# GpSimd computes the second norm's variance and reciprocal root ahead of the other tile's normalised input

## The chip, the cores and the metric

The kernel runs on one core of one Trainium2 chip. The metric is device time in microseconds (us) of one execution, lower is better.

## The reference

A batch of 16 sequences of 256 steps and 256 features goes through a gated linear recurrence with cross attention to a context, and then through a feed-forward block whose activations and weights are quantised:

```python
def step(carry, xs):                      # 256 steps, one after the other
    r, state = carry
    qt, kt, vt = xs                       # qt = layernorm(x), kt = vt = context
    r = decay * r + kt * vt
    retained = (qt * r).reshape(B, D)
    inp = retained @ Wi.T + bi
    gate = jax.nn.sigmoid(inp @ Wg.T + bg)
    blended = gate * state + (1.0 - gate) * inp
    state = jnp.tanh(blended @ A.T + inp @ Bm.T)
    out = state @ Wo.T + bo
    return ((r, state), out)

x = x + recurrence(layernorm(x), context)
n = layernorm(x)                          # the second norm
gate = silu(bitlinear(n, w_gate))         # bitlinear: rows rounded to 8 bits, weights to -1, 0, 1
x = x + bitlinear(gate * bitlinear(n, w_up), w_down)
```

The only part that can't be done for many steps at once is `state`: each step needs the one before it.

## The kernel before

A tile is 8 time steps of all 16 sequences, which makes 128 rows; there are 32 tiles. The program is a software pipeline written out by hand: every engine runs a loop over phases `p` from -3 to 36, and in one phase it does a fixed list of small pieces for several tiles at once. Tile p is in its recurrence (its steps 0 to 5 in phase p, its steps 6 and 7 early in phase p + 1), tile p + 1 gets its input, gate and candidate, tile p + 2 is normalised (`xn`), tile p - 1 gets its residual sum `x2` and its second norm (`y`), and tiles p - 2 to p - 5 are in the feed-forward block. Each engine takes its list in order; a semaphore wait at the head of one piece holds everything behind it on that engine. There is no scheduler.

One step s of the recurrence for tile p is a loop over engines:

- ScalarE makes the state from the sums in PSUM (`new_state`, L363).
- VectorE and GpSimd both read that state. VectorE multiplies it by the gate and rounds to float16 (`kept_high`, L606, into `kept_hi`). GpSimd makes the same product in float32 (`kept_full`, L222, into `kept`) and subtracts the rounded part (`kept_low`, L230, into `kept_lo`, which needs `kept` and `kept_hi`).
- TensorE multiplies A by the high part and then by the low part (`hi_products` and `lo_products`, both L855), eight small matmuls each. After the low part the next state can be made.

In step 3 alone VectorE does `kept` and `kept_lo` as well (its own rows of L222 and L230), since GpSimd is busy with a long instruction there. Between the two halves of a step and between steps TensorE has other products in its list (L885, L898, L905, L939, L950, L960, L975, L989).

The pieces around the change are these. The first norm of tile p + 2 is `norm_stats`, `norm_mean` (VectorE, L617 and L625 into `mv1`), `variance` and `reciprocal_root` (GpSimd, L292 and L299 into `rstd1`) and `input_normed` (GpSimd, L308, a 128x256 tile into `xn`, which TensorE transposes in `turn_xn`, L950). The second norm of tile p - 1 is the same on `x2`: `norm_stats` and `norm_mean` on VectorE (into `mv2`), `variance` and `reciprocal_root` on GpSimd (into `rstd2`), and then `normed` on VectorE (L688, into `y`). Behind `normed`, VectorE has the `kept_high` of step 4, the largest value and the step size of `y` (L695, L702, L710), `candidate` (L663), the `kept_high` of step 5 and `y_rounded` (L717). VectorE's own list around the place is:

```python
kept_high(p, 2); norm_stats(p + 3, 1); norm_stats(p - 1, 2); norm_mean(p - 1, 2); down_step(p - 3)
kept_high(p, 3); kept_full(dve, nc.vector, p, 3); kept_low(dve, nc.vector, p, 3)
up_quarter(p - 2, 0); normed(p - 1)       # the next phase's list begins with step 4
```

During the first phases VectorE also rounds and clamps the feed-forward weights (L586 and L589, 128x1024 each).

Of the kernel before, what the change touches and what calls it, by code (L numbers as in the profile page):

```python
# [54 lines left out]
def gated_recurrence_ffn(nc, x, ctx_t, wi, bi, wg, bg, a, bm, wo, bo, decay, w_gate, w_up, w_down, out):  # L55
    with ExitStack() as stack:
# [133 lines left out]
        def active(tile):  # L190
            return 0 <= tile < TILES

        def after(eng, semaphore, tile, each=1):

            if tile >= 0:
                eng.wait_ge(semaphore, (tile + 1) * each)

        def after_load(eng, ring_of_sems, tile):
            if tile >= 0:
                n = len(ring_of_sems)  # L200
                eng.wait_ge(ring_of_sems[tile % n], 16 * (tile // n + 1))

        def state_before(eng, tile, s):
            if s == 0:
                after(eng, state_done[LAST], tile - 1)
                return state[(tile - 1) % 2][:, :, LAST, :]
            after(eng, state_done[s - 1], tile)
            return state[tile % 2][:, :, s - 1, :]

        def steps_taken(tile, s):  # L210

            return active(tile) and (tile, s) != (0, 0)
# [4 lines left out]
        def kept_full(eng, ops, tile, s):  # L217
            if not steps_taken(tile, s):
                return
            if s == 0:  # L220
                after(eng, scaled_gate_done, tile)
            ops.tensor_tensor(kept[:, :, :], state_before(eng, tile, s), scaled_gate[tile % 2][:, :, s, :],  # L222
                              ALU.mult).then_inc(kept_done[s], 1)

        def kept_low(eng, ops, tile, s):
            if not steps_taken(tile, s):
                return
            after_step(eng, kept_done, tile, s)
            after_step(eng, hi_done, tile, s)
            ops.tensor_tensor(kept_lo[:, :, :], kept[:, :, :], kept_hi[:, :, :], ALU.subtract).then_inc(lo_done[s], 1)  # L230
# [54 lines left out]
        @block.gpsimd  # L285
        def _(pool):
            def variance(tile, n):
                if not active(tile):
                    return
                after(pool, mv_done[n - 1], tile)  # L290
                after(pool, xn_done if n == 1 else y_done, tile - 1)
                nc.gpsimd.tensor_tensor(var[n - 1][:, :], mv[n - 1][:, 1:2], eps[:, :],  # L292
                                        ALU.add).then_inc(var_done[n - 1], 1)

            def reciprocal_root(tile, n):
                if not active(tile):
                    return
                after(pool, var_done[n - 1], tile)
                nc.gpsimd.tensor_tensor(rstd[n - 1][:, :], var[n - 1][:, :], minus_half[:, :],  # L299
                                        ALU.pow).then_inc(rstd_done[n - 1], 1)  # L300

            def input_normed(tile):
                if not active(tile):
                    return
                after_load(pool, x_loaded, tile)
                after(pool, rstd_done[0], tile)
                after(pool, xn_t_done, tile - 1)
                nc.gpsimd.tensor_scalar(xn[:, :], x_in[tile % RING][:, :], mv[0][:, 0:1], rstd[0][:, :], ALU.subtract,  # L308
                                        ALU.mult).then_inc(xn_done, 1)

            def add_bias(tile):
                if not active(tile):
                    return
                after_load(pool, res_loaded, tile)
                if tile == 0:
                    pool.wait_ge(small_w, 48)
                r = x_res[tile % RING]
                nc.gpsimd.tensor_tensor(r[:, :], r[:, :], bo_sb[:, :], ALU.add).then_inc(bo_added, 1)

            nc.gpsimd.memset(minus_half[:, :], -0.5)  # L320
            nc.gpsimd.memset(eps[:, :], LN_EPS)
            nc.gpsimd.memset(ones[:, :], 1.0).then_inc(pool_const, 1)
            nc.gpsimd.memset(ident[:, :], 0.0).then_inc(ident_zero, 1)
            pool.wait_ge(ident_zero, 1)
            nc.gpsimd.affine_select(out=ident[:, :], in_=ident[:, :], compare_op=ALU.not_equal, fill=1.0, base=0,
                                    pattern=[[-1, P]], channel_multiplier=1).then_inc(ident_zero, 1)
            pool.wait_ge(ident_zero, 2)
            nc.gpsimd.tensor_copy(ident_f16[:, :], ident[:, :]).then_inc(ident_done, 1)
            pool.wait_ge(pool_const, 1)
            for p in range(FIRST_PHASE, END_PHASE):  # L330
                kept_full(pool, nc.gpsimd, p - 1, 6)
                kept_low(pool, nc.gpsimd, p - 1, 6)
                add_bias(p + 1)
                kept_full(pool, nc.gpsimd, p - 1, 7)
                kept_low(pool, nc.gpsimd, p - 1, 7)
                variance(p + 2, 1)
                kept_full(pool, nc.gpsimd, p, 0)
                kept_low(pool, nc.gpsimd, p, 0)
                reciprocal_root(p + 2, 1)
                kept_full(pool, nc.gpsimd, p, 1)  # L340
                kept_low(pool, nc.gpsimd, p, 1)
                kept_full(pool, nc.gpsimd, p, 2)
                kept_low(pool, nc.gpsimd, p, 2)
                input_normed(p + 2)
                variance(p - 1, 2)
                reciprocal_root(p - 1, 2)
                kept_full(pool, nc.gpsimd, p, 4)
                kept_low(pool, nc.gpsimd, p, 4)
                kept_full(pool, nc.gpsimd, p, 5)
                kept_low(pool, nc.gpsimd, p, 5)  # L350
# [754 lines left out]
```

## Time and profile before

| | |
|---|---|
| time, median of 3 runs | 420.98 us (419.08 to 421.14) |
| the profiled execution, its own time | 421.4 us |
| its span (first to last instruction) | 419.5 us |
| mean granted TensorE clock over the span | 0.94 |
| busy: TensorE matmul / weight load | 378.9 us (90%) / 333.9 us (80%) |
| busy: VectorE | 340.9 us (81%) |
| busy: ScalarE | 260.6 us (62%) |
| busy: GpSimd | 223.4 us (53%) |

In the profile's rows PE is TensorE's matmuls, PEld its weight loads, DVE is VectorE, ACT is ScalarE and POOL is GpSimd. The granted clock is a share of TensorE's full 2.4 GHz. Matmuls are pipelined, so that a row's time of a PE group holds its drain as well, and spans on POOL are rough; starts are the better measure there. The 1.9 us between the profiled execution's own time and its span lie outside the instructions.

### The profile page before, as it was taken

Reading aid. Unit: us, or ns where it says so; the run is one execution under the profiler, and the core shown is the slowest. Engines: PE = TensorE matmul, PEld = TensorE weight load, DVE = VectorE, ACT = ScalarE, POOL = GpSimd, SP = SyncE. Lnnn points to the kernel's source line nnn. Section 1 sums busy time; section 2 is a strip of 40 time slices with the busy share of each in tenths; the row PEclk is TensorE's granted clock in tenths of the full one; section 3 lists DMA queues with packets and bytes.
Section 4 is the critical chain, followed back from the end, with each engine's and each line's share of the span. In section 5 each row is a group of like instructions: output and inputs, shape, how many; then the busy total and the mean of one; then the engine's idle time right before and its main releaser. Section 6 shows DMA issues by size and latency. Waiting matters only on the chain.

```text
span 419.5 us, 16403 instructions
## 1 busy us (share of the span) xinstructions
PE 378.9 (90%) x5790; PEld 333.9 (80%) x5880; DVE 340.9 (81%) x1316; ACT 260.6 (62%) x694; POOL 223.4 (53%) x648
## 2 busy tenths in 40 slices
PE   1378999999999999999999999999999999998853
PEld 1377888888889888888888988888888888886421
DVE  4256678888998888888988898898888888888671
ACT  2436556676666666677667666666667766765532
POOL 3155566666555665655566655566656556643200
PEclk9856599999999999999999999999999999999865
DMA  8800112223242334342322232233333422113222
GB/s 265 348 27 2 40 41 63 56 63 75 48 73 65 80 77 78 78 79 77 79 69 63 52 80 63 64 78 77 78 77 79 78 52 42 36 32 41 55 47 63
DMA packets 54033, 30.82 MB, mean 73 GB/s; under 512 B 36416, under 2 KB 52928, under 8 KB 53568
## 3 DMA queue, kind: packets, MB, share of 16 engines
q1 hardware_dynamic: 53376, 28.72, 28.7%
q8 instruction: 47, 0.77, 0.8%
q10 hardware_dynamic: 576, 1.05, 0.8%
q14 instruction: 34, 0.28, 0.2%
HBM read 17.17 MB, written 4.19 MB: 51 GB/s over the span
## 4 chain that ended last, share of the span: by engine, by line
PE 78%; DVE 5%; issue 5%; POOL 3%; ACT 2%; DMA 1%; another core or an unknown queue 1%; POOLq 0%; DVEq 0%; ACTq 0%
PE z_bank L855 28%; PE z_bank L905 14%; PE front L885 7%; PE z_bank L939 7%; PE down_bank L989 6%; PE front L898 6%; PE u_bank L975 4%; PE g_bank L975 3%; PE front L950 2%; ACT state L363 1%; PE g_bank L960 1%; POOL xn L308 1%; POOL kept_lo L230 1%; DMA hq_t<-hq 1%
## 5 line engine op out<-in xcount | busy, mean ns | idle before, releaser
L363 ACT ACTIVATE state<-z_bank 128x32 f32<-128x32 f32 x256 | 50.5, 197 | 109.5 <-PE z_bank L855 105.8
L222 POOL TENSOR_TENSOR kept<-state,scaled_gate 128x32 f32<-128x32 f32 x223 | 57.8, 259 | 109.4 <-ACT state L363 108.2
L855 PEld LDWEIGHTS z_bank<-kept_hi,a_part 128*128 128x128 f16 x2040 | 82.0, 97 | 29.0 <-DVE kept_hi L606 14.2
L855 PE MATMUL z_bank<-kept_hi,a_part 128*128 128x16 f16 x2040 | 90.2, 170 | 5.7 <-DVE kept_hi L606 3.0
L855 PE MATMUL z_bank<-kept_lo,a_part 128*128 128x16 f16 x2040 | 90.8, 171 | 3.1 <-DVE kept_lo L230 1.2
L855 PEld LDWEIGHTS z_bank<-kept_lo,a_part 128*128 128x128 f16 x2040 | 68.8, 96 | 12.0 <-POOL kept_lo L230 1.6
L230 POOL TENSOR_TENSOR kept_lo<-kept,kept_hi 128x32 f16<-128x32 f32 x223 | 57.6, 258 | 38.2 <-DVE kept_hi L606 27.1
L989 PE MATMUL down_bank<-w_q,hq_t 128*128 128x256 bf16 x256 | 59.4, 287 | 6.5 <-DVE x_out L796 3.3
L606 DVE TENSOR_TENSOR kept_hi<-state,scaled_gate 128x32 f16<-128x32 f32 x255 | 48.6, 191 | 20.0 <-ACT state L363 17.6
L438 ACT ACTIVATE silu<-g_bank,gu_step 128x512 f32<-128x512 f32 x64 | 44.0, 687 | 17.0 <-remote 13.3
L739 DVE TENSOR_TENSOR h<-silu,u_bank 128x256 f32<-128x256 f32 x128 | 52.9, 415 | 1.4 <-issue 0.8
L747 DVE TENSOR_REDUCE h_max<-h 128x1 f32<-128x256 f32 x128 | 52.1, 410 | 0.1
L885 PE MATMUL front<-ret,wi_sb 128*128 128x128 f32 x256 | 40.6, 285 | 4.8 <-DVE ret L653 2.9
L905 PE MATMUL z_bank<-inp,bm_sb 128*128 128x128 f32 x256 | 41.2, 285 | 1.5
L905 PE MATMUL z_bank<-cand,a_sb 128*128 128x128 f32 x256 | 42.3, 290 | 0.1
L898 PE MATMUL front<-inp,wg_sb 128*128 128x128 f32 x256 | 41.8, 289 | 0.6 <-ACT inp L376 0.4
L898 PEld LDWEIGHTS front<-inp,wg_sb 128*128 128x128 f32 x256 | 40.2, 202 | 2.3 <-issue 0.6
L905 PEld LDWEIGHTS z_bank<-inp,bm_sb 128*128 128x128 f32 x256 | 40.1, 201 | 2.2
L885 PEld LDWEIGHTS front<-ret,wi_sb 128*128 128x128 f32 x256 | 37.3, 199 | 4.2 <-issue 3.0
L308 POOL TENSOR_SCALAR xn<-x_in,mv,rstd 128x256 f32<-128x256 f32 x32 | 40.1, 1254 | 0.6 <-issue 0.4
L446 ACT ACTIVATE h_round<-h,h_scale 128x1024 f32<-128x1024 f32 x32 | 36.5, 1141 | 3.1 <-DVE h_scale L777 3.1
L905 PEld LDWEIGHTS z_bank<-cand,a_sb 128*128 128x128 f32 x256 | 37.4, 199 | 1.1
(88 smaller groups left out, 709.1 us busy)
## 6 DMA issues: line engine op xcount, KB each, us to landing
x_in<-x SPq DMA_DIRECT2D x32, 128.0 KB, 2.2
ctx_in<-ctx_t SPq DMA_DIRECT2D x32, 128.0 KB, 2.3
x_res<-x SPq DMA_DIRECT2D x32, 128.0 KB, 2.1
out<-x_out SPq DMA_DIRECT2D x32, 128.0 KB, 1.7
w_f<-w_gate SPq DMA_DIRECT2D x1, 1024.0 KB, 7.3
w_f<-w_up SPq DMA_DIRECT2D x1, 1024.0 KB, 9.3
w_f<-w_down SPq DMA_DIRECT2D x1, 1024.0 KB, 11.4
hq_t<-hq SPq DMA_TRANSPOSE x32, 3.1
```

Of the source, the lines that this page charges most:

```text
L222: ops.tensor_tensor(kept[:, :, :], state_before(eng, tile, s), scaled_gate[tile % 2][:, :, s, :], ALU.mult).then_inc(kept_done[s], 1)
L230: ops.tensor_tensor(kept_lo[:, :, :], kept[:, :, :], kept_hi[:, :, :], ALU.subtract).then_inc(lo_done[s], 1)
L308: nc.gpsimd.tensor_scalar(xn[:, :], x_in[tile % RING][:, :], mv[0][:, 0:1], rstd[0][:, :], ALU.subtract, ALU.mult).then_inc(xn_done, 1)
L363: nc.scalar.activation(state[tile % 2][:, :, s, :], z[tile % 2][:, :, s, :], ACT.Tanh, scale=z_scale).then_inc(state_done[s], 1)
L606: nc.vector.tensor_tensor(kept_hi[:, :, :], state_before(dve, tile, s), scaled_gate[tile % 2][:, :, s, :], ALU.mult).then_inc(hi_done[s], 1)
L739: nc.vector.tensor_tensor(h[:, quarter], silu[:, quarter], u_bank[n][:, at:at + QUARTER], ALU.mult).then_inc(up_done[q], 1)
L747: nc.vector.tensor_reduce(h_max[:, q:q + 1], h[:, q * QUARTER:(q + 1) * QUARTER], AX.X, ALU.max, apply_absolute_value=True).then_inc(h_max ...
L855: last = nc.tensor.matmul(z[tile % 2][:, n, s, :], a_part[part][:, k, n * P:(n + 1) * P], kept_part[:, k, :], start=False, stop=True, skip ...
L885: last = nc.tensor.matmul(inp_ps[:, n, :], wi_sb[:, k, n * P:(n + 1) * P], moving[:, k, :], start=(k == 0), stop=(k == KB - 1))
L898: last = nc.tensor.matmul(gate_ps[:, n, :], wg_sb[:, k, n * P:(n + 1) * P], inp[:, k, :], start=(k == 0), stop=(k == KB - 1))
L905: return nc.tensor.matmul(z_bank[tile % 2][:, n * P:(n + 1) * P], weights[:, k, n * P:(n + 1) * P], moving[:, k, :], start=start, stop=Tru ...
L989: last = nc.tensor.matmul(down_ps, hq_tile[:, j, :], wdown_q[:, j, :], start=(j == 0), stop=(j == JB - 1))
```

## The change

In GpSimd's list the two pieces of the second norm of tile p - 1 move ahead of `xn` of tile p + 2. Nothing else is edited.

```diff
@@ -341,9 +341,9 @@
                 kept_low(pool, nc.gpsimd, p, 1)
                 kept_full(pool, nc.gpsimd, p, 2)
                 kept_low(pool, nc.gpsimd, p, 2)
-                input_normed(p + 2)
                 variance(p - 1, 2)
                 reciprocal_root(p - 1, 2)
+                input_normed(p + 2)
                 kept_full(pool, nc.gpsimd, p, 4)
                 kept_low(pool, nc.gpsimd, p, 4)
                 kept_full(pool, nc.gpsimd, p, 5)
```

How the instructions stand on GpSimd in a phase in the middle of the program, from step 2 to step 5, before (the brackets give the semaphores that an instruction waits for; `mv_done1` is the second norm's `mv2`, `state_done3` the state of step 3, `hi_done4` the high part of step 4):

```order
L222 TENSOR_TENSOR kept<-state0,scaled_gate0 128x32 [waits state_done1]
L230 TENSOR_TENSOR kept_lo<-kept,kept_hi 128x32 [waits hi_done2,kept_done2]
L308 TENSOR_SCALAR xn<-x_in0,mv1,rstd1 128x256 [waits xn_t_done,rstd_done0,x_loaded0]
L292 TENSOR_TENSOR var2<-mv2,eps 128x1 [waits y_done,mv_done1]
L299 TENSOR_TENSOR rstd2<-var2,minus_half 128x1 [waits var_done1]
L222 TENSOR_TENSOR kept<-state0,scaled_gate0 128x32 [waits state_done3]
L230 TENSOR_TENSOR kept_lo<-kept,kept_hi 128x32 [waits hi_done4,kept_done4]
L222 TENSOR_TENSOR kept<-state0,scaled_gate0 128x32 [waits state_done4]
```

And the same place on GpSimd with the change:

```order
L222 TENSOR_TENSOR kept<-state0,scaled_gate0 128x32 [waits state_done1]
L230 TENSOR_TENSOR kept_lo<-kept,kept_hi 128x32 [waits hi_done2,kept_done2]
L292 TENSOR_TENSOR var2<-mv2,eps 128x1 [waits y_done,mv_done1]
L299 TENSOR_TENSOR rstd2<-var2,minus_half 128x1 [waits var_done1]
L308 TENSOR_SCALAR xn<-x_in0,mv1,rstd1 128x256 [waits xn_t_done,rstd_done0,x_loaded0]
L222 TENSOR_TENSOR kept<-state0,scaled_gate0 128x32 [waits state_done3]
L230 TENSOR_TENSOR kept_lo<-kept,kept_hi 128x32 [waits hi_done4,kept_done4]
L222 TENSOR_TENSOR kept<-state0,scaled_gate0 128x32 [waits state_done4]
```

The two 128x1 instructions went ahead of the 128x256 one, and with them their wait on `mv_done1`; both orders have the `kept` and `kept_lo` of step 4 behind the three.

VectorE's order is the same before and with the change. This is the place in it where `mv2` is made and `rstd2` is waited for (`rstd_done1`), up to the high part of step 4:

```order
L625 BN_AGGR mv2<-stats2 128x2 [waits var_done1,y_done,stats_done1]
L787 TENSOR_SCALAR d_step1<-h_clip,w_mean 128x1 [waits out_done,h_clip_done]
L606 TENSOR_TENSOR kept_hi<-state0,scaled_gate0 128x32 [waits state_done2]
L222 TENSOR_TENSOR kept<-state0,scaled_gate0 128x32 [waits state_done2]
L230 TENSOR_TENSOR kept_lo<-kept,kept_hi 128x32 [waits hi_done3,kept_done3]
L739 TENSOR_TENSOR h<-silu,u_bank0 128x256 [waits h_round_done,silu_done0,u_done0]
L688 TENSOR_SCALAR y<-x23,mv2,rstd2 128x256 [waits y_round_done,rstd_done1]
L606 TENSOR_TENSOR kept_hi<-state0,scaled_gate0 128x32 [waits state_done3]
```

Nothing moved here; `mv2` stands five instructions ahead of `y`, which stands directly ahead of the high part of step 4.

## Rows read from the trace of the kernel before

**Rows 1.** The page: clock in 40 slices, and shares of the last chain.
```profile
PEclk9856599999999999999999999999999999999865
...
PE 78%; DVE 5%; issue 5%; POOL 3%; ACT 2%; DMA 1%; another core or an unknown queue 1%; POOLq 0%; DVEq 0%; ACTq 0%
```

**Rows 2.** The chain that ended last, around step 4 (start us, us, what).
```profile
207.02 0.67 PE z_bank L905 x6
...
208.03 0.03 issue
```

**Rows 3.** Timeline of GpSimd, one phase, steps 2 to 5 (start, us, instruction, [idle before]).
```profile
204.82 0.24 POOL L230 TENSOR_TENSOR kept_lo<-kept,kept_hi 128x32 f16<-128x32 f32 x1 [0.19 <-DVE kept_hi L606]
205.04 1.22 POOL L308 TENSOR_SCALAR xn<-x_in,mv,rstd 128x256 f32<-128x256 f32 x1
206.24 0.19 POOL L292 TENSOR_TENSOR var<-mv,eps 128x1 f32<-128x1 f32 x1
206.51 0.56 POOL L299 TENSOR_TENSOR rstd<-var,minus_half 128x1 f32<-128x1 f32 x1
207.03 0.25 POOL L222 TENSOR_TENSOR kept<-state,scaled_gate 128x32 f32<-128x32 f32 x1
207.76 0.25 POOL L230 TENSOR_TENSOR kept_lo<-kept,kept_hi 128x32 f16<-128x32 f32 x1 [0.48 <-DVE kept_hi L606]
208.73 0.26 POOL L222 TENSOR_TENSOR kept<-state,scaled_gate 128x32 f32<-128x32 f32 x1 [0.72 <-ACT state L363]
209.07 0.24 POOL L230 TENSOR_TENSOR kept_lo<-kept,kept_hi 128x32 f16<-128x32 f32 x1
```

**Rows 4.** Timeline of VectorE, the same phase.
```profile
205.37 0.18 DVE L625 BATCH_NORM_AGGREGATE mv<-stats 128x2 f32<-128x6 f32 x1
...
206.18 0.42 DVE L739 TENSOR_TENSOR h<-silu,u_bank 128x256 f32<-128x256 f32 x1
...
207.10 0.42 DVE L688 TENSOR_SCALAR y<-x,mv,rstd 128x256 f32<-128x256 f32 x1 [0.50 <-POOL rstd L299]
207.43 0.18 DVE L606 TENSOR_TENSOR kept_hi<-state,scaled_gate 128x32 f16<-128x32 f32 x1
...
210.02 0.19 DVE L606 TENSOR_TENSOR kept_hi<-state,scaled_gate 128x32 f16<-128x32 f32 x1 [0.22 <-ACT state L363]
```

**Rows 5.** Timeline of TensorE's weight loads, the same phase: steps 4 and 5.
```profile
207.67 0.27 PEld L855 LDWEIGHTS z_bank<-kept_hi,a_part 128*128 128x128 f16 x8 [0.18 <-DVE kept_hi L606]
...
208.06 0.27 PEld L855 LDWEIGHTS z_bank<-kept_lo,a_part 128*128 128x128 f16 x8
...
209.04 0.36 PEld L855 LDWEIGHTS z_bank<-kept_hi,a_part 128*128 128x128 f16 x8
```

**Rows 6.** Timeline of ScalarE, the same phase: the state of step 3.
```profile
206.71 0.20 ACT L363 ACTIVATE state<-z_bank 128x32 f32<-128x32 f32 x1
```

**Rows 7.** All waits, in total: engine line <- waited for: us, times, longest.
```profile
DVE y L688 <- POOL rstd L299: 15.4, 30, 0.8
```

**Rows 8.** Timeline of phase 30, which has no xn: VectorE and GpSimd.
```profile
375.16 0.18 DVE L625 BATCH_NORM_AGGREGATE mv<-stats 128x2 f32<-128x6 f32 x1
...
375.42 0.19 POOL L292 TENSOR_TENSOR var<-mv,eps 128x1 f32<-128x1 f32 x1 [0.27 <-DVE mv L625]
```

**Rows 9.** Timeline of phase 3, GpSimd and VectorE.
```profile
69.12 1.22 POOL L308 TENSOR_SCALAR xn<-x_in,mv,rstd 128x256 f32<-128x256 f32 x1
...
69.40 0.18 DVE L625 BATCH_NORM_AGGREGATE mv<-stats 128x2 f32<-128x6 f32 x1
```

**Rows 10.** Timeline of phase 29, the last with both norms.
```profile
363.80 0.18 DVE L625 BATCH_NORM_AGGREGATE mv<-stats 128x2 f32<-128x6 f32 x1
363.80 1.23 POOL L308 TENSOR_SCALAR xn<-x_in,mv,rstd 128x256 f32<-128x256 f32 x1
```

**Rows 11.** Timeline of phase 1: xn while VectorE clamps weights.
```profile
45.53 1.64 POOL L308 TENSOR_SCALAR xn<-x_in,mv,rstd 128x256 f32<-128x256 f32 x1 [0.24 <-issue]
...
46.23 0.68 DVE L589 TENSOR_SCALAR w_f<-w_f 128x1024 f32<-128x1024 f32 x1
```

## The prediction

> **What bounds the kernel now.** I read the page first. The last chain is 78% TensorE, and the granted clock stands at 9 tenths or more in nearly all slices behind the start [rows 1]. So the time is TensorE's list plus whatever holds it up. I then followed the chain through one phase in the middle, and the phases there repeat: `xn` starts every 11.28 us or so. The chain goes from one TensorE piece to the next, with stops of a few hundredths of a us. One is the 0.03 us ahead of the low products of step 4 [rows 2]. A second stop is hidden in that view. The products L905 are charged until 207.69, drain included, and the weight loads for step 4's high products show an idle time of 0.18 us in front of them, released by `kept_hi` [rows 2, 5]. The reader should see that step 4 is the one step of the phase where TensorE waits for what GpSimd did, by two ways.
>
> The first way goes over VectorE. `rstd` starts at 206.51, takes 0.56, and `y` starts at 207.10 after an idle time of 0.50 [rows 3, 4]. That wait comes 30 times and sums to 15.4 us [rows 7]. `kept_hi` of step 4 stands right behind `y` and starts at 207.43, though its state was ready at 206.91 [rows 4, 6]. So the high products start late, at 207.67 [rows 5].
>
> The second way is GpSimd's own. Behind `rstd` stands `kept` of step 4, at 207.03. Then `kept_lo` idles 0.48 us for `kept_hi`, starts at 207.76, ends at 208.01, and 0.05 us later the loads of the low products start [rows 3, 5]. The state of step 4 needs those. The question is what happens to both ways.
>
> **The change, part by part.** Nothing is added or removed: three instructions of GpSimd are permuted in 29 phases (p = 1 to 29, where both tiles exist), and no DMA is issued by any of them.
>
> *The wait that moves.* Before, `var` started at 206.24, long after its input: `mv` starts at 205.37 and ends at 205.55 [rows 3, 4]. Now `var` is next behind `kept_lo` of step 2, and GpSimd gets there at 205.04, where `xn` starts today [rows 3]. It must wait for `mv`. Phase 30 shows that case: `mv` starts at 375.16 and `var` at 375.42, 0.26 later [rows 8]. Here that puts `var` at 205.63. GpSimd idles 0.59 us where it had work. Queued behind the waiting instruction are `rstd`, `xn`, and `kept` and `kept_lo` of step 4.
>
> *GpSimd's new times*, with the distances between starts of today [rows 3]: `var` to `rstd` 0.27, `rstd` to the next 0.52, `xn` to the next 1.20. That gives `rstd` at 205.90, `xn` at 206.42, `kept` at 207.62. It was 207.03, so it is 0.59 later.
>
> *VectorE.* `rstd` is done at 205.90 + 0.56 = 206.46. The idle time of 0.50 ahead of `y` then goes: VectorE is free at 206.60 (`h` ends there [rows 4]), and `y` runs from 206.60 to 207.02. `kept_hi` of step 4 waits for its state alone (206.91) and starts at about 207.03, 0.40 earlier. The high products start at about 207.67 - 0.18 = 207.49.
>
> *The low part.* The next distance, `kept` to an unhindered `kept_lo`, is 209.07 - 208.73 = 0.34 [rows 3]. So `kept_lo` starts at 207.62 + 0.34 = 207.96 where it was 207.76, and the low products are 0.20 us late. The high products being early buys nothing: the list behind them begins with the low ones, and TensorE would stand for about half a us there. What is late next is the state of step 4, then step 5, and so the whole rest of the phase. I find no later wait that doesn't itself hang on a state: VectorE's own idle time at step 6 is 0.22, for a state [rows 4], and the loads of step 5 follow at 209.04 without a wait [rows 5].
>
> *Xn meets y.* Before, `xn` ran beside small products of VectorE; now `y` (206.60 to 207.02) lies wholly inside `xn` (206.42 to 207.64). No row has these two together. The nearest is phase 1: a `xn` with a weight clamp of VectorE inside took 1.64 instead of 1.22, 0.42 more, while the clamp took 0.68 [rows 3, 11]. Both are VectorE instructions with one tile in and one out. The bounds for `y` are zero (the short one is absorbed) and, by time, 0.42 x 0.42 / 0.68 = 0.26. By elements, 256 against 1024, it is 0.105; I take that, since it lies between and a fixed part of either instruction should hold nobody. It lands on `kept`, and with it on `kept_lo`, one for one.
>
> The Trainium skill (SBUF — State Buffer, section "Who interferes with whom") puts it differently: of a GpSimd instruction and a VectorE one in a two-port mode, the one that started first keeps the shared ports and the other fully blocks. Phase 1 speaks against that in this kernel: `xn` started first, and it was `xn` that became longer, not the clamp behind it [rows 11]. By the rule `y` would be held to the end of `xn`, which is the third rival below.
>
> *Xn itself later.* It ends at about 207.75 instead of 206.26. Its reader is the transpose L950, which stands on TensorE behind step 4's low products, at 208.06 and later [rows 5]. Nothing.
>
> *The other phases.* In phases 5 to 28, 24 of them, `mv` starts 0.33 behind today's `xn`, as in the rows above; I checked each. In phases 2 to 4 it starts 0.28 behind [rows 9]: 0.05 less, so 0.15 each. In phase 29 both start at 363.80 [rows 10]; the whole delay of `kept` is then 0.26, about what its `kept_lo` can bear, so zero. Phase 1 is alike in this (`mv` 0.02 behind) and zero too.
>
> *Sum:* 24 x 0.20 + 3 x 0.15 = 5.3 us for the wait, and 27 x 0.105 = 2.8 us for `y` inside `xn`. Together 8.1 us. The profiled execution took 421.4 us, so 429.5; it stood 0.4 above the median, so 429.1 us against 420.98, or 1.9% slower. With the bounds of the second term it is 420.98 + 5.3 = 426.3 at the low end and 420.98 + 5.3 + 27 x 0.26 = 433.3 at the high one.
>
> **The rivals.**
>
> 1. *Faster.* The wait ahead of `y` goes and nothing replaces it. That needs `mv` early: `kept_lo` is back at its time of today when `mv` starts 0.20 us earlier against `xn`'s present start, 0.30 with the second term. VectorE would have to carry the 0.50 us that it gains at `y` round the whole phase into `mv`. Then TensorE gets back its 0.18 and 0.03 per phase: 27 x 0.21 = 5.7 us, giving 415.3 us. For it: VectorE is 81% busy. Against it: VectorE idles for a state at step 6 [rows 4], so that an earlier `y` is only a longer idle time there. Chance 0.05.
>
> 2. *No change.* The delay at step 4 is real, but something between it and the next phase gives it back, since the steps differ in slack. Then 421.0 us. Against it: each such place that I found moves with a state. Chance 0.08.
>
> 3. *Y is held by xn.* GpSimd keeps VectorE out until `xn` ends at 207.64 and `y` starts only then; `kept_hi`, 0.33 behind it [rows 4], starts at 207.97 instead of 207.43. The high and low products are 0.54 late: 27 x 0.54 = 14.6, giving 435.6 us. Against it: phase 1 [rows 11]. Chance 0.06.
>
> That the change doesn't do what it says is excluded by the two orders of GpSimd.
>
> **How the numbers follow.** The forecast, 426.3 to 433.3 with its likeliest value 429.1, has 0.81. The range of 424.8 to 433.0 leaves out rival 1, rival 2 and rival 3 (0.19 together), and reaches below the forecast's low end by the 1 to 1.5 us that separate runs of one kernel here. A measurement of this kernel can tell about 0.5%, 2.1 us, from no change. Slower by more than that are the forecast and rival 3: 0.87. Within it is rival 2: 0.08. Faster is rival 1: 0.05.
>
> **What would show each step.** In the changed profile GpSimd's `var` should show an idle time for `mv` of nearly 0.6 us in some 27 phases. VectorE's `y` should have no wait for `rstd`, and `kept_hi` of step 4 should start right behind its state. `kept_lo` of step 4 should follow `kept` by 0.34 with no idle time. TensorE's weight loads should show a new wait of 0.4 to 0.5 us for GpSimd's `kept_lo`, once a phase, 11 to 14 us in all, and less for `kept_hi`. `xn` should take about 1.3 us, and phases should be some 0.3 us longer than 11.28. I am wrong if `mv` comes early enough that `var` doesn't wait, if `xn` stays at 1.22 (then 426.3), if `y` takes over 1 us (rival 3), or if the phase keeps its length although step 4 is late.

## The result, and the profile after

The changed kernel takes 431.66 us in the median (430.99 to 432.29), against 421.06 us for the kernel before in the same comparison. The ratio is 1.0262, with a 95% interval of 1.0228 to 1.0297: slower by 2.6%, some 11 us. The profiled execution took 431.89 us, and its span is 430.0 us, 10.5 more than before.

The page of the changed kernel, clock and shares of the last chain; beside [rows 1], the clock is all but the same and the chain is another:

```profile
PEclk9767699999999999999999999999999999999685
...
DVE 31%; issue 18%; POOL 17%; PE 16%; ACT 7%; another core or an unknown queue 3%; DVEq 1%; DMA 1%; POOLq 0%; ACTq 0%
```

TensorE's share went from 78% to 16%. The chain now runs through VectorE and GpSimd. The totals of all waits of the changed kernel name the new waits (engine line <- waited for: us, times, longest):

```profile
DVE kept_hi L606 <- ACT state L363: 39.5, 84, 1.1
POOL var L292 <- DVE mv L625: 24.0, 35, 4.9
PEld z_bank L855 <- POOL kept_lo L230: 22.6, 37, 0.8
PE z_bank L855 <- POOL kept_lo L230: 18.7, 31, 0.7
...
PEld z_bank L855 <- DVE kept_hi L606: 9.0, 36, 0.6
```

VectorE's wait for `rstd`, 15.4 us in total [rows 7], is down to a single one of 0.5. GpSimd waits for `mv`, and TensorE waits for GpSimd's `kept_lo`. The timeline of one phase of the changed kernel, around step 4, answers to [rows 3 to 6] (start, us, instruction, [idle before]):

```profile
210.19 0.24 POOL L230 TENSOR_TENSOR kept_lo<-kept,kept_hi 128x32 f16<-128x32 f32 x1 [0.19 <-DVE kept_hi L606]
...
210.75 0.18 DVE L625 BATCH_NORM_AGGREGATE mv<-stats 128x2 f32<-128x6 f32 x1
...
211.01 0.19 POOL L292 TENSOR_TENSOR var<-mv,eps 128x1 f32<-128x1 f32 x1 [0.57 <-DVE mv L625]
...
211.28 0.55 POOL L299 TENSOR_TENSOR rstd<-var,minus_half 128x1 f32<-128x1 f32 x1
...
211.82 1.22 POOL L308 TENSOR_SCALAR xn<-x_in,mv,rstd 128x256 f32<-128x256 f32 x1
...
211.89 0.62 DVE L688 TENSOR_SCALAR y<-x,mv,rstd 128x256 f32<-128x256 f32 x1
...
212.43 0.18 DVE L606 TENSOR_TENSOR kept_hi<-state,scaled_gate 128x32 f16<-128x32 f32 x1
...
212.79 0.36 PEld L855 LDWEIGHTS z_bank<-kept_hi,a_part 128*128 128x128 f16 x8
212.84 0.42 ACT L406 ACTIVATE fresh<-gate 128x256 f32<-128x256 f32 x1
...
213.01 0.25 POOL L222 TENSOR_TENSOR kept<-state,scaled_gate 128x32 f32<-128x32 f32 x1
...
213.30 0.43 DVE L663 TENSOR_TENSOR cand<-fresh,inp 128x256 f32<-128x256 f32 x1
213.34 0.48 POOL L230 TENSOR_TENSOR kept_lo<-kept,kept_hi 128x32 f16<-128x32 f32 x1
213.88 0.26 PEld L855 LDWEIGHTS z_bank<-kept_lo,a_part 128*128 128x128 f16 x8 [0.73 <-POOL kept_lo L230]
```

Read from the top: `var` idles 0.57 us for `mv` and starts 0.26 us after it. `rstd`, `xn`, `kept` and `kept_lo` follow at distances of 0.27, 0.54, 1.19 and 0.33, within 0.02 us of those before. `y` starts without a wait, and the loads of the high products have none either. Then comes something that [rows 3] don't have: `kept_lo` takes 0.48 us instead of 0.24 or 0.25, and it starts 0.04 us after `cand` (L663). The low products wait 0.73 us for it. `cand` was not there before. In the trace of the kernel before it started at 208.30, with `y` late, well behind a `kept_lo` of 207.76 to 208.01:

```profile
208.30 0.42 DVE L663 TENSOR_TENSOR cand<-fresh,inp 128x256 f32<-128x256 f32 x1
```

With `y` early it starts as soon as its input `fresh` is done (212.84 + 0.42). VectorE's own list would allow it at about the same moment: `y_scale` (L710), directly ahead of it, starts at 213.19, and the distance of 0.11 us from there to `cand` is that of the kernel before (208.19 to 208.30).

The changed kernel's own trace holds a phase in which `cand` happens to be late (start, us, instruction):

```profile
272.12 0.24 POOL L230 TENSOR_TENSOR kept_lo<-kept,kept_hi 128x32 f16<-128x32 f32 x1
...
272.43 0.43 DVE L663 TENSOR_TENSOR cand<-fresh,inp 128x256 f32<-128x256 f32 x1 [0.30 <-issue]
```

There `kept_lo` takes 0.24, and this phase is 11.49 us long, from the low products of step 4 in one phase to those in the next, where its neighbours are 11.73. The phase before the change was 11.28. So the 0.45 us seems to fall into 0.21 for the order and 0.24 for `cand`.

### The profile page after: what moved, and what is told of

It is laid out like the page before. It is cut to its first block, busy times and chain, and to the rows that moved or that the text cites. A ratio compares the mean times of both kernels' runs of the same rounds, so it can differ in the third digit from the quotient of the medians.

```text
span 430.0 us, 16403 instructions
## 1 busy us (share of the span) xinstructions
PE 371.5 (86%) x5790; PEld 331.2 (77%) x5880; DVE 345.4 (80%) x1316; ACT 260.5 (61%) x694; POOL 230.5 (54%) x648
## 4 chain that ended last, share of the span: by engine, by line
DVE 31%; issue 18%; POOL 17%; PE 16%; ACT 7%; another core or an unknown queue 3%; DVEq 1%; DMA 1%; POOLq 0%; ACTq 0%
PE z_bank L855 7%; POOL xn L308 6%; POOL kept_lo L230 4%; DVE stats L617 4%; ACT silu L438 4%; POOL rstd L299 4%; DVE ret L653 4%; DVE x_out L796 3%; DVE h L739 3%; PE z_bank L905 3%; DVE x L680 3%; DVE z_clamped L671 2%; DVE mv L625 2%; DVE h_max L747 2%
## 5 line engine op out<-in xcount | busy, mean ns | idle before, releaser
L855 PEld LDWEIGHTS z_bank<-kept_hi,a_part 128*128 128x128 f16 x2040 | 83.8, 97 | 23.9 <-DVE kept_hi L606 9.0
L230 POOL TENSOR_TENSOR kept_lo<-kept,kept_hi 128x32 f16<-128x32 f32 x223 | 63.8, 286 | 26.7 <-DVE kept_hi L606 13.2
L739 DVE TENSOR_TENSOR h<-silu,u_bank 128x256 f32<-128x256 f32 x128 | 52.9, 416 | 0.8 <-ACT h_round L446 0.6
L747 DVE TENSOR_REDUCE h_max<-h 128x1 f32<-128x256 f32 x128 | 52.1, 411 | 0.1
L898 PE MATMUL front<-inp,wg_sb 128*128 128x128 f32 x256 | 40.6, 283 | 0.6 <-ACT inp L376 0.4
L898 PEld LDWEIGHTS front<-inp,wg_sb 128*128 128x128 f32 x256 | 39.0, 196 | 2.3 <-issue 0.6
L975 PE MATMUL u_bank<-w_q,yq_t 128*128 128x512 bf16 x98 | 38.0, 398 | 0.1
```

The lines of the kernel that those rows point to most:

```text
L739: nc.vector.tensor_tensor(h[:, quarter], silu[:, quarter], u_bank[n][:, at:at + QUARTER], ALU.mult).then_inc(up_done[q], 1)
L747: nc.vector.tensor_reduce(h_max[:, q:q + 1], h[:, q * QUARTER:(q + 1) * QUARTER], AX.X, ALU.max, apply_absolute_value=True).then_inc(h_max ...
L855: last = nc.tensor.matmul(z[tile % 2][:, n, s, :], a_part[part][:, k, n * P:(n + 1) * P], kept_part[:, k, :], start=False, stop=True, skip ...
L898: last = nc.tensor.matmul(gate_ps[:, n, :], wg_sb[:, k, n * P:(n + 1) * P], inp[:, k, :], start=(k == 0), stop=(k == KB - 1))
```

## The experiments

**Theory A**, formed from these rows: the loss per phase is about 0.20 us because GpSimd's three instructions now start at `mv`, plus 0.24 us because `cand` of VectorE holds up `kept_lo` of GpSimd while it runs. **Theory B**: the second part has nothing to do with `cand`; `kept_lo` is long for another reason, and delays add up one for one.

**Cand moved away.** On VectorE, `max_quarter` (L747, the largest value of a 128x256 piece of `h`) goes ahead of `cand`. Here and below, `...` in a diff stands for lines left out:

```diff
+                max_quarter(p - 3, 0)
                 candidate(p)
...
                 y_rounded(dve, p - 2)
                 up_quarter(p - 3, 1)
-                max_quarter(p - 3, 0)
```

> The changed kernel with one move on VectorE: the 128x256 maximum (L747) goes ahead of cand (L663), so that cand starts some 0.35 us later and meets no kept_lo. Theory A (cand holds up GpSimd's kept_lo of step 4): kept_lo there takes 0.24 to 0.25 us instead of 0.48, the phase is 11.49 us instead of 11.73, and the time falls by 27 x 0.24 = 6.5 us from 431.7 to about 425. Theory B (kept_lo of step 4 is long for another reason, such as standing close behind xn): kept_lo stays at 0.48 and the time at 431 to 432.

Measured: 426.01 us, ratio 1.0107 (1.0084 to 1.0129). One phase of it:

```profile
208.76 1.23 POOL L308 TENSOR_SCALAR xn<-x_in,mv,rstd 128x256 f32<-128x256 f32 x1
...
208.84 0.62 DVE L688 TENSOR_SCALAR y<-x,mv,rstd 128x256 f32<-128x256 f32 x1
...
210.21 0.42 DVE L747 TENSOR_REDUCE h_max<-h 128x1 f32<-128x256 f32 x1
210.29 0.24 POOL L230 TENSOR_TENSOR kept_lo<-kept,kept_hi 128x32 f16<-128x32 f32 x1
210.55 0.41 DVE L663 TENSOR_TENSOR cand<-fresh,inp 128x256 f32<-128x256 f32 x1
210.58 0.26 PEld L855 LDWEIGHTS z_bank<-kept_lo,a_part 128*128 128x128 f16 x8 [0.49 <-POOL kept_lo L230]
```

`kept_lo` is 0.24 again, TensorE's wait 0.49 instead of 0.73, and the phase is 11.51. Theory A holds and B falls: `kept_lo` stands as close behind `xn` as it did. It also started while VectorE was 0.08 us into the maximum, which takes as long as `cand` but has one input, and it was not held. From here, about 1.1% of the loss is the order and 1.5% is `cand`.

**The same move on the kernel before**, as a control:

> The kernel before with the maximum ahead of cand, as the control of that move. There is no kept_lo under cand there, and VectorE has no idle time between y and the high part of step 5: cand ends 0.35 us later and kept_hi of step 5 with it, TensorE had 0.10 us of room, so 29 x 0.25 = 7.2 us more, about 428 us. If the move is good by itself it is 421 or less.

Measured: 426.59 us, ratio 1.0157 (1.0135 to 1.0179); the phase is 11.52. The move is a loss by itself, so the gain above came from getting `cand` out of the way. It was expected as lateness of `cand` alone, 0.25 a phase, and the 0.24 is there. The trace shows besides that GpSimd's `kept` of step 5 is held up (start, us, instruction):

```profile
211.85 0.42 DVE L663 TENSOR_TENSOR cand<-fresh,inp 128x256 f32<-128x256 f32 x1
211.97 0.40 POOL L222 TENSOR_TENSOR kept<-state,scaled_gate 128x32 f32<-128x32 f32 x1 [0.72 <-ACT state L363]
212.18 0.24 DVE L606 TENSOR_TENSOR kept_hi<-state,scaled_gate 128x32 f16<-128x32 f32 x1
```

`kept` takes 0.40 instead of 0.26 and ends 0.10 us after `cand`. The longer `kept` isn't what costs here: `kept_lo` behind it starts at 212.56, after an idle time of 0.19 for `kept_hi`, which stands behind `cand` on VectorE.

**Cand in two halves.** Same work and result, two instructions:

```diff
-                nc.vector.tensor_tensor(cand[:, :, :], fresh[:, :, :], inp[:, :, :], ALU.mult).then_inc(cand_done, 1)
+                nc.vector.tensor_tensor(cand[:, 0, :], fresh[:, 0, :], inp[:, 0, :], ALU.mult)
+                nc.vector.tensor_tensor(cand[:, 1, :], fresh[:, 1, :], inp[:, 1, :], ALU.mult).then_inc(cand_done, 1)
```

> The changed kernel with cand (L663, 128x256) made by two instructions of 128x128 each, same result. Theory A1 (GpSimd's kept_lo is held to the end of the VectorE instruction that is running): it is let go at the end of the first half, some 0.13 us earlier than now, takes about 0.34 us instead of 0.48, and the time falls by 27 x 0.13 = 3.5 us from 431.7 to about 428. Theory A2 (it is held as long as VectorE has such work one after the other): kept_lo stays at 0.48 or grows to 0.6, and the time stays at 431.7 or rises to 434.

Measured: 428.71 us, ratio 1.0216 (1.0185 to 1.0247). One phase of it:

```profile
201.46 0.29 DVE L663 TENSOR_TENSOR cand<-fresh,inp 128x128 f32<-128x128 f32 x1
201.51 0.35 POOL L230 TENSOR_TENSOR kept_lo<-kept,kept_hi 128x32 f16<-128x32 f32 x1
201.67 0.33 DVE L664 TENSOR_TENSOR cand<-fresh,inp 128x128 f32<-128x128 f32 x1
```

The first half ends at 201.75 and `kept_lo` at 201.86. In the whole `cand` it was 213.73 and 213.82. `kept_lo` ends some 0.10 us after the instruction that it met, and isn't held for as long as VectorE is at such work (A1, not A2). The phase is 11.60 instead of 11.73, which is the 0.13 expected. The interval of the ratio overlaps that of the changed kernel (1.0228 to 1.0297), so it is the trace that tells the two theories apart, and not the time.

**Mv earlier.** The second norm's statistics and mean go ahead of the first norm's statistics:

```diff
-                norm_stats(p + 3, 1)
                 norm_stats(p - 1, 2)
                 norm_mean(p - 1, 2)
+                norm_stats(p + 3, 1)
```

> The changed kernel with one move on VectorE: the second norm's statistics and mean go ahead of the first norm's statistics, so that mv of the second norm comes 0.34 us earlier. GpSimd's wait for mv falls from 0.57 to 0.23 us, kept and kept_lo of step 4 start 0.34 earlier. Theory A (0.20 us from the wait for mv plus 0.24 us from cand): kept_lo then ends ahead of cand, takes 0.25, and the low products start 0.58 us earlier; 27 x 0.58 = 15.7, about 416 us, below the kernel before. Theory B (the wait for mv alone moves): 27 x 0.34 = 9.2, about 422.5 us.

Measured: 416.93 us, ratio 0.9902 (0.9885 to 0.9919), faster than the kernel before. One phase of it:

```profile
213.97 0.18 DVE L625 BATCH_NORM_AGGREGATE mv<-stats 128x2 f32<-128x6 f32 x1
...
214.23 0.19 POOL L292 TENSOR_TENSOR var<-mv,eps 128x1 f32<-128x1 f32 x1 [0.24 <-DVE mv L625]
...
215.04 1.24 POOL L308 TENSOR_SCALAR xn<-x_in,mv,rstd 128x256 f32<-128x256 f32 x1
...
215.44 0.41 DVE L688 TENSOR_SCALAR y<-x,mv,rstd 128x256 f32<-128x256 f32 x1
...
216.59 0.24 POOL L230 TENSOR_TENSOR kept_lo<-kept,kept_hi 128x32 f16<-128x32 f32 x1
...
216.84 0.42 DVE L663 TENSOR_TENSOR cand<-fresh,inp 128x256 f32<-128x256 f32 x1
216.89 0.27 PEld L855 LDWEIGHTS z_bank<-kept_lo,a_part 128*128 128x128 f16 x8 [0.19 <-POOL kept_lo L230]
```

GpSimd's wait is 0.24 instead of 0.57, `kept_lo` ends just as `cand` starts, and TensorE waits 0.19 instead of 0.73. The phase is 11.19, 0.54 less than in the changed kernel for 0.33 less of waiting: both parts of theory A are in that number. A second run of the same kernel gave 417.38 us.

> The changed kernel with the second norm's statistics first, a second time and in more rounds, since it is the fastest version so far and the run with both moves on VectorE came out 0.4 of a hundredth above it in ratio, although its phase is as long (11.19 us). If the two are the same kernel in time, the ratio to the kernel before lies between 0.990 and 0.994; if the maximum ahead of cand costs something, it is 0.990 again.

Its ratio is 0.9930 (0.9906 to 0.9954); the two intervals overlap, and a gain of 0.7 to 1% is what can be said.

**The same order of the statistics on the kernel before:**

> The kernel before, with the same move of the statistics as in the run on the changed kernel, as its control. GpSimd's var stands behind xn there and mv is 0.7 us early already, so both theories expect no change: 421 us within 0.3%. A gain here would mean that the order of the statistics helps by itself.

Measured: 421.40 us, ratio 0.9986 (0.9971 to 1.0001): no change that can be told from noise. Of the two kernels, only the one in which GpSimd waits for `mv` gains.

**Both moves on the changed kernel:**

> The changed kernel with both moves on VectorE, the second norm's statistics first and the maximum ahead of cand. With the statistics first alone the trace shows kept_lo of step 4 at 0.24 us, ended as cand starts, so cand has nothing left to hold: 417 us, the same as with the statistics first alone, within 0.3%. If cand still cost something, 1 to 3 us less.

Measured: 417.30 us, ratio 0.9942 (0.9920 to 0.9964), with a phase of 11.19, the same as with the statistics first alone. `cand` starts 0.2 us after `kept_lo` has ended there, and it buys nothing more.

**Y behind the high part of step 4, on the kernel before.** This edit takes away the wait in front of `kept_hi` and leaves GpSimd alone:

```diff
                 kept_high(p - 1, 4)
                 prepare(p - 1, 4)
+                normed(p - 2)
                 y_largest(p - 2)
...
                 up_quarter(p - 2, 0)
-                normed(p - 1)
```

> The kernel before, GpSimd untouched, with y (L688) put behind the high part of step 4 on VectorE instead of ahead of it: the wait for rstd no longer stands in front of kept_hi. If the wait ahead of y cost TensorE time by kept_hi alone, kept_hi of step 4 starts 0.40 us earlier, the low products up to 0.24 us earlier, and 29 x 0.24 = 7.0 us are gained: 414.5 us. If VectorE has no slack behind y, cand ends no earlier and holds kept_hi of step 5 where it is, and no more than 0.05 us a phase is gained: about 420 us.

Measured: 419.09 us, ratio 0.9973 (0.9957 to 0.9989), the second of the two expectations. One phase of it, steps 4 and 5:

```profile
206.08 0.19 DVE L606 TENSOR_TENSOR kept_hi<-state,scaled_gate 128x32 f16<-128x32 f32 x1 [0.35 <-ACT state L363]
...
206.84 0.27 PEld L855 LDWEIGHTS z_bank<-kept_lo,a_part 128*128 128x128 f16 x8
...
207.44 0.42 DVE L663 TENSOR_TENSOR cand<-fresh,inp 128x256 f32<-128x256 f32 x1
207.52 0.45 POOL L222 TENSOR_TENSOR kept<-state,scaled_gate 128x32 f32<-128x32 f32 x1 [0.77 <-ACT state L363]
207.78 0.24 DVE L606 TENSOR_TENSOR kept_hi<-state,scaled_gate 128x32 f16<-128x32 f32 x1
```

Step 4 is early, and step 5 gives most of it back: `kept_hi` of step 5 stands behind `cand` on VectorE, and GpSimd's `kept`, held meanwhile (0.45 instead of 0.26), ends at 207.97, before that `kept_hi` does (207.78 + 0.24). The phase is 11.22, 0.06 less than before.

**Mv later, twice.** The first of these put `down_step` ahead of `norm_mean`:

> The changed kernel with down_step ahead of norm_mean of the second norm on VectorE: mv comes 0.10 us later. Theory A: kept_lo of step 4 starts 0.10 later but is let go when cand ends, at the same time as now, takes about 0.38, and the time stays at 431 to 432 us. Theory B (delays add up one for one): 27 x 0.10 = 2.7 us more, about 434.4 us.

Measured: 432.04 us, ratio 1.0256 (1.0239 to 1.0273). This tells nothing: `mv` waits for its statistics in either order, started 0.44 us behind them as without the move, and `var` waited the same 0.57 us. The second put `norm_mean` behind the high part of step 3:

```diff
-                norm_mean(p - 1, 2)
                 down_step(p - 3)
                 kept_high(p, 3)
                 prepare(p, 3)
+                norm_mean(p - 1, 2)
```

> The changed kernel with norm_mean of the second norm behind the high part of step 3 on VectorE (the run with down_step ahead of it had left mv where it was, since mv waits for its statistics): mv comes 0.48 us later, and step 3 some 0.10 later since its kept stands behind mv. Theory A: kept_lo of step 4 starts after cand has ended, takes 0.24 again, and the low products are 0.48 + 0.10 - 0.24 = 0.34 later than now; 27 x 0.34 = 9.2 us, about 441 us. Theory B (the two delays have nothing to do with each other): kept_lo stays at 0.48, the low products are 0.58 later, 15.7 us, about 447 us.

Measured: 448.37 us, ratio 1.0666 (1.0635 to 1.0696), near the number given to theory B. One phase of it:

```profile
208.41 0.55 POOL L299 TENSOR_TENSOR rstd<-var,minus_half 128x1 f32<-128x1 f32 x1
...
208.99 0.65 DVE L688 TENSOR_SCALAR y<-x,mv,rstd 128x256 f32<-128x256 f32 x1 [0.30 <-POOL rstd L299]
209.57 0.42 ACT L406 ACTIVATE fresh<-gate 128x256 f32<-128x256 f32 x1
...
210.43 0.42 DVE L663 TENSOR_TENSOR cand<-fresh,inp 128x256 f32<-128x256 f32 x1
210.48 0.48 POOL L230 TENSOR_TENSOR kept_lo<-kept,kept_hi 128x32 f16<-128x32 f32 x1
```

My expectation for theory A was wrong, and so was that for B: the phases grew by 0.49 (11.73 to 12.22), where A had 0.34 and B 0.58. That the whole comes near the number of B is chance, since phases 1 to 4 and 29 grew by more. I had `cand` stay where it was, tied to `fresh`. But with `mv` that late `y` waits for `rstd` again, and `cand`, with four instructions between it and `y`, moves with it: it starts 0.44 us after `fresh` is done. `kept_lo` hangs on the same `rstd` by way of `xn`, so the two meet again. The time doesn't tell A from B. One phase of this run does: there `cand` comes late (284.40), `kept_lo` (284.10) takes 0.24 again, and the phase is 11.99 long instead of 12.22. So do the two runs that changed `cand` alone.

## Why the prediction was right or wrong

- **The wait that moves** was right. `var` starts 0.26 us after `mv`; its idle time is 0.57 where 0.59 was worked out, and the distances from there to `kept_lo` came within 0.02. With `cand` out of the way the phase is 11.51, 0.23 above 11.28, where the sum had 0.20, and the kernel 1.1% above the one before, 4.5 us, where it had 5.3 (the ends of the program gave something back, see the sum below).
- **Y without its wait**, and the high products with none, was right. That this buys nothing was right too, since TensorE then waits for the low part.
- **Xn meets y** is the step that failed. It had 0.105 us a phase of longer `xn`, 2.8 us in all. `xn` stayed at 1.22. It was `y` that took longer, 0.62 instead of 0.41, and `kept_hi` behind it still came without holding TensorE. What stood in its place is `cand` on `kept_lo`, 0.24 us a phase. I had moved `y` forward in my own timetable and stopped there. The next long instruction behind it, `cand`, moved forward as well, up to its other input, which was ready at 0.08 us ahead of the new start of `kept_lo`. Laying the two new timetables side by side down to there would have shown the meeting, and one row of the kernel before, a `kept` of 0.46 under a late `cand` (shown in the last section), its price. The prediction's own sign came too: with `xn` at 1.22 the time was to be 426.3, and it was 431.66. I had also written that kept_lo "should follow kept by 0.34 with no idle time", which it does: what grew was its duration, which I had not questioned.
- **What ran beside xn before** was read too narrowly. It was not only small products: the second norm's statistics, a 128x256 instruction of VectorE, ran from 204.93 for 0.40 us, over the start of `xn`, and `xn` took its usual 1.22.
- **The sum**: 8.1 us were forecast and 10.6 measured (431.66 - 421.06). Its first term, the order, was 5.3 and is about 4.5 (0.0107 of 421); the second was 2.8 and is about 6.5 (1.0262 - 1.0107 = 0.0155 of 421), from another mechanism. The sum left out the ends of the program: in the two profiled executions the stretch from step 4 of phase 1 to step 4 of phase 29 grew by 11.3 us (317.62 to 328.93), and what lies outside it became 0.8 shorter. That the time fell inside the range in spite of the wrong second term is luck: the upper bound of that term, 0.26 a phase, was worked out for `y` inside `xn`, and happens to be near the 0.24 that `cand` cost.
- **Rival 1** (faster) did not come by itself, but its condition, an early `mv`, was right: with `mv` 0.33 us earlier the kernel is at 416.93 and 417.38 us, where the rival had 415.3. **Rival 3** (`y` held to the end of `xn`) did not happen: `y` ended at 212.51, `xn` at 213.04.
- **The rule of the Trainium skill** I argued down with one row of phase 1. The Trainium skill (SBUF — State Buffer, section "Who interferes with whom") also says that a VectorE instruction with two inputs in SBUF contends with a GpSimd instruction that reads SBUF. For `cand` and `kept_lo` the runs agree: `cand` started first and `kept_lo` got 0.48, and 0.35 with half a `cand`. For `y` in `xn` they agree in part: behind the start of `xn` `y` is held, but not to its end. For VectorE's small products inside `xn`, two inputs each, they don't: in the kernel before those at 205.74 and 205.85 took 0.19 and 0.18, with `xn` at 1.22.
- **Left open**: why `cand` holds GpSimd. Its length isn't the reason, since the maximum (L747) and `h` (L739) are as long and leave `kept_lo` at 0.24 (last section). `cand` differs from both in having two inputs in SBUF. No run changes that in `cand` alone, so that its inputs are the reason is likely and not shown.

## What to carry to other kernels

When a wait is removed from one engine, draw up the new times of both engines past the first gain, to the next long instruction: what a faster engine reaches sooner may run on top of the other's critical piece. Look at the durations of GpSimd's instructions as well as its waits, since the hold by VectorE showed here as a longer instruction (0.48 instead of 0.24) and not as idle time. And a producer's place in its own list (here `mv`, one statistics instruction too late) can decide whether moving its consumer forward pays: the same edit cost 2.6% with `mv` late, and together with an earlier `mv` it gained 0.7 to 1%.

## What the runs showed of the hardware

In these runs, GpSimd's small instructions ended 0.09 to 0.11 us after the end of a `cand`, a VectorE product of two SBUF tiles, that had started before them: `kept_lo` after the whole `cand` (213.73, 213.82) and after half of it (201.75, 201.86), `kept` after `cand` in the two runs on the kernel before (207.86 and 207.97; 212.27 and 212.37). The trace of the kernel before has the meeting once, in a phase in which `cand` came late:

```profile
265.21 0.43 DVE L663 TENSOR_TENSOR cand<-fresh,inp 128x256 f32<-128x256 f32 x1 [0.30 <-issue]
265.29 0.46 POOL L222 TENSOR_TENSOR kept<-state,scaled_gate 128x32 f32<-128x32 f32 x1 [0.72 <-ACT state L363]
```

A VectorE product of the same size with one input in PSUM (`u_bank`), started ahead of a `kept_lo`, leaves it at 0.24, here in the changed kernel:

```profile
214.88 0.41 DVE L739 TENSOR_TENSOR h<-silu,u_bank 128x256 f32<-128x256 f32 x1
214.89 0.24 POOL L230 TENSOR_TENSOR kept_lo<-kept,kept_hi 128x32 f16<-128x32 f32 x1
```

The maximum, with one input, left it at 0.24 as well (210.21 and 210.29, above). One input is no safeguard in itself: at the start of the kernel before, a `kept_lo` that began at 40.59, 0.28 us into a 128x1024 weight clamp (L589, 0.75 us), took 0.58.

The other way round, `y` in `xn`, the place of the start went with the cost: `y` started 0.07 us into `xn` took 0.62, started 0.04 us into it (with `norm_mean` late) 0.65, so that it ended 0.69 us after the start of `xn` both times; started 0.40 us into it, it took 0.41, with `xn` at 1.22 to 1.24. The changed kernel's phase 29 shows the last case too:

```profile
375.93 1.24 POOL L308 TENSOR_SCALAR xn<-x_in,mv,rstd 128x256 f32<-128x256 f32 x1
...
376.33 0.41 DVE L688 TENSOR_SCALAR y<-x,mv,rstd 128x256 f32<-128x256 f32 x1
```
